# A linear-attention and binary-convolution kernel: token-major x by DMA transposes, every context in three bf16 products

### What does this kernel compute?

```python
# first layer, 8 heads of 32
xn  = (x - mean_c(x)) / sqrt(var_c(x) + 1e-5) * g + b
qkv = einsum('bchw,oc->bohw', xn, w_qkv)        # w_qkv: 768 x 64
q   = q * 32 ** -0.5
k   = softmax(k, axis=-1)                       # over the 1024 tokens
context = einsum('bhcn,bhdn->bhcd', k, v)
out = einsum('bhcd,bhcn->bhdn', context, q)
x   = einsum('bchw,oc->bohw', out, w_out) + b_out + xn
# second layer
y   = conv3x3(sign(x), sign(W))                 # padding 1
x   = (y - mean_bhw(y)) * gamma / sqrt(var_bhw(y) + 1e-5) + beta + x
```

### What does the change do?

The DMA queue on SP transposes each image of S (128 x 1024 bf16) into XTS, which now holds all 8 images; the PE transposes of x, their copies on ACT and DVE, and the float32 tile XT are gone. A transpose waits for its image's stacking DMAs and for the constant rows, and stands in the SP queue between the stacking DMAs of one pair and those of the next. Every image's context is now made of bf16 products: x high and low against E's high part, then x high against E_lo. In a transposed tile the high and low halves of x stand in swapped order for odd images, so `context` takes half `b % 2`. Of the four groups of E_lo per image, GpSimd subtracts 4, 4, 3, 3, 3, 3, 3, 2, and DVE the rest. GpSimd's stream has the new subtractions of images 0 to 2 behind the splits of units 4, 5 and 6, of image 3 behind unit 7 and the clearing of SG's border.

```diff
@@ -37,8 +37,7 @@
     LAST = B - 1
     UZ = C + 1
     AHEAD = 4
-    SPLIT = 4
-    POOL_GROUPS = (3, 3, 3, 2)
+    POOL_GROUPS = (4, 4, 3, 3, 3, 3, 3, 2)
     MINUS_ONES = -1.0 - 0xBF80 / 2.0 ** 23
 
     SCALED = ((4,), (5,), (6, 7), (1,), (0,), (2, 3))
@@ -101,8 +100,7 @@
         x_hi = sb("x_hi", [P, PAIRS, N], bf16)
         x_lo = sb("x_lo", [P, PAIRS, N], bf16)
         S = sb("S", [P, B, N], bf16)
-        XT = sb("XT", [P, 4, CH, C])
-        XTS = sb("XTS", [P, 4, CH, 2, C], bf16)
+        XTS = sb("XTS", [P, B, CH, 2, C], bf16)
         mxp = sb("mxp", [P, HALVES, 2, NT], bf16)
         mx = sb("mx", [P, 2, 2, NT], bf16)
         E = sb("E", [P, 2, CH, HID])
@@ -134,9 +132,6 @@
         def pv(n):
             return ps[:, 4 + n % 2 if n < AHEAD else 3, :]
 
-        def xt_ps(n):
-            return ps[:, 6 if n < AHEAD else 3, :]
-
         def row_ps(q):
             return ps[:, 0 if q else 7, 0:HID]
 
...
+        transposed = [sem(f"transposed{b}") for b in range(B)]
...
@@ -235,6 +224,16 @@
                 sp.dma_start(S[C + 1:P, 0, part], x_lo[1:C, 0, part]).then_inc(stacked_first[h], 16)
             sp.dma_start(S[C + 1:P, 1, :], x_hi[C + 1:P, 0, :]).then_inc(stacked[0], 16)
             sp.dma_start(S[1:C, 1, :], x_lo[C + 1:P, 0, :]).then_inc(stacked[0], 16)
+            def transpose_image(b, count):
+                sp.wait_ge(stacked[b // 2], count)
+                sp.wait_ge(s_const, 4 if b < 2 else 8)
+                sp.dma_start_transpose(XTS[:, b].rearrange("p k e c -> p k (e c)"), S[:, b, :]
+                                       ).then_inc(transposed[b], 16)
+
+            for h in range(HALVES):
+                sp.wait_ge(stacked_first[h], 32)
+            transpose_image(0, 32)
+            transpose_image(1, 32)
             for q in range(1, PAIRS):
                 wait_hi(sp, 2 * q + 1)
                 sp.dma_start(S[1:C, q * 2, :], x_hi[1:C, q, :]).then_inc(stacked[q], 16)
@@ -242,6 +241,8 @@
                 sp.wait_ge(lo_ready, 2 * q + 2)
                 sp.dma_start(S[C + 1:P, q * 2, :], x_lo[1:C, q, :]).then_inc(stacked[q], 16)
                 sp.dma_start(S[1:C, q * 2 + 1, :], x_lo[C + 1:P, q, :]).then_inc(stacked[q], 16)
+                transpose_image(2 * q, 64)
+                transpose_image(2 * q + 1, 64)
             for q in two:
                 sp.wait_ge(x1_ready, HALVES * (q + 1))
                 for d in two:
@@ -298,10 +299,13 @@
                 nc.gpsimd.tensor_tensor(x_lo[:, q, part], XN[:, q, part], x_hi[:, q, part], ALU.subtract
                                         ).then_inc(lo_ready, 1)
 
+            def split_exp(b):
+                for g in range(POOL_GROUPS[b]):
+                    pool.wait_ge(exp_ready, b * GROUPS + g + 1)
+                    e, e_hi, e_lo = exp_parts(b, g)
+                    nc.gpsimd.tensor_tensor(e_lo, e, e_hi, ALU.subtract).then_inc(elo_pool, 1)
+
             constant_rows(0, 1, 0)
-            nc.gpsimd.memset(XT[:, :, :, 0:1], -1.0).then_inc(xt_const, 1)
-            for e in two:
-                nc.gpsimd.memset(XTS[:, :, :, e, 0:1], e - 1.0).then_inc(xt_const, 1)
             constant_rows(1, PAIRS, 4)
             split_lo(0)
             split_lo(1)
@@ -315,19 +319,18 @@
             split_hi(4)
             split_square(5)
             split_lo(4)
-            nc.gpsimd.memset(SG[:, :, 0:H + 2:H + 1, :], 0.0).then_inc(sg_zeroed, 1)
-            pool.wait_ge(sg_zeroed, 1)
-            nc.gpsimd.memset(SG[:, :, :, 0:W + 2:W + 1], 0.0).then_inc(sg_zeroed, 1)
+            split_exp(0)
             for n in range(5, UNITS):
                 split_hi(n)
                 if n + 1 < UNITS:
                     split_square(n + 1)
                 split_lo(n)
-            for b in range(SPLIT, B):
-                for g in range(POOL_GROUPS[b - SPLIT]):
-                    pool.wait_ge(exp_ready, b * GROUPS + g + 1)
-                    e, e_hi, e_lo = exp_parts(b, g)
-                    nc.gpsimd.tensor_tensor(e_lo, e, e_hi, ALU.subtract).then_inc(elo_pool, 1)
+                split_exp(n - 4)
+            nc.gpsimd.memset(SG[:, :, 0:H + 2:H + 1, :], 0.0).then_inc(sg_zeroed, 1)
+            pool.wait_ge(sg_zeroed, 1)
+            nc.gpsimd.memset(SG[:, :, :, 0:W + 2:W + 1], 0.0).then_inc(sg_zeroed, 1)
+            for b in range(4, B):
+                split_exp(b)
 
             nc.gpsimd.memset(act_records[:, :, 0:1], float(len(ACT_STATS) * BANK // RECORDS)).then_inc(st_counts, 1)
             for part in ((4,), (5,), (6, 7)):
@@ -360,14 +363,6 @@
                 if n >= 2:
                     act.wait_ge(scaled, n - 1)
                 nc.scalar.activation(rstd[:, n % 2, :], lnv[:, n % 2, :], ACT.Exp, scale=-0.5).then_inc(rstd_ready, 1)
-
-            def keep_xt(n):
-                q, h = n // HALVES, n % HALVES
-                act.wait_ge(xt_done, n + 1)
-                src = xt_ps(n).rearrange("p (k d c) -> p k d c", d=2, c=C)
-                for d in two:
-                    last = nc.scalar.copy(XT[:, 2 * q + d, h * CPB:(h + 1) * CPB, 1:C], src[:, :, d, 1:C])
-                last.then_inc(xt_act, 1)
 
             def row(b, done):
                 d = b % 2
@@ -390,7 +385,6 @@
             nc.scalar.copy(w_t[:, HID:3 * HID], o_ps[0:C, :]).then_inc(wtqv_ready, 1)
             log_var(2)
             inverse_std(2)
-            keep_xt(0)
             row(0, 1)
             log_var(3)
             inverse_std(3)
@@ -440,8 +434,6 @@
                     keep_pt(b - 2)
                 exp(b, 0)
                 exp(b, 1)
-                if b < 2:
-                    keep_xt(2 * b + 1)
                 if b in (0, 2):
                     log_var(b + AHEAD)
                     inverse_std(b + AHEAD)
@@ -455,8 +447,6 @@
                     query_value_weights()
                     row(1, 2)
                 exp(b, 3)
-                if b == 0:
-                    keep_xt(2)
                 if b == 1:
                     out_weights()
                 if b + 1 < AHEAD:
@@ -553,17 +543,8 @@
                 dve.wait_ge(scaled, n + 1)
                 nc.vector.tensor_copy(x_hi[:, 0, part], XN[:, 0, part]).then_inc(hi_first, 1)
 
-            def keep_xt(n):
-                q, h = n // HALVES, n % HALVES
-                dve.wait_ge(xt_done, n + 1)
-                src = xt_ps(n).bitcast(bf16).rearrange("p (e k d c) -> p k e d c", e=2, d=2, c=C)
-                for d in two:
-                    last = nc.vector.tensor_copy(XTS[:, 2 * q + d - SPLIT, h * CPB:(h + 1) * CPB, :, 1:C],
-                                                 src[:, :, :, d, 1:C])
-                last.then_inc(xt_dve, 1)
-
             def split_exp(b):
-                for g in range(POOL_GROUPS[b - SPLIT], GROUPS):
+                for g in range(POOL_GROUPS[b], GROUPS):
                     dve.wait_ge(exp_ready, b * GROUPS + g + 1)
                     e, e_hi, e_lo = exp_parts(b, g)
                     nc.vector.tensor_tensor(e_lo, e, e_hi, ALU.subtract).then_inc(elo_dve, 1)
@@ -660,26 +641,24 @@
             normalise(5)
             half_max(1, 1, 1)
             join_max(1)
-            keep_xt(4)
 
             half_max(2, 0, 0)
             normalise(6)
             scale_r(0)
             half_max(2, 0, 1)
-            keep_xt(5)
 
             half_max(2, 1, 0)
+            split_exp(2)
             half_max(2, 1, 1)
             join_max(2)
             scale_r(1)
             normalise(7)
-            keep_xt(6)
 
             split_m(0)
             half_max(3, 0, 0)
             scale_r(2)
+            split_exp(3)
             half_max(3, 0, 1)
-            keep_xt(7)
 
             half_max(3, 1, 0)
             scale_r(3)
@@ -743,8 +722,8 @@
                     pe.wait_ge(lnv_ready, n - 1)
                 if n == AHEAD:
                     pe.wait_ge(scaled, AHEAD)
-                if n > AHEAD + 1:
-                    wait_xt(pe, n - 2)
+                if n > AHEAD:
+                    pe.wait_ge(lnv_ready, n)
                 if n <= AHEAD:
                     nc.tensor.matmul(pv(n), mean_mat[:], sq[:, n % 2, :], start=True, stop=True).then_inc(var_done, 1)
                 else:
@@ -752,29 +731,6 @@
                                      start=True, stop=False)
                     nc.tensor.matmul(pv(n), mean_bf[:], sq_lo[:, n % 2, :], start=False, stop=True
                                      ).then_inc(var_done, 1)
-
-            def transpose_x(n):
-                q, h = n // HALVES, n % HALVES
-                pe.wait_ge(lo_ready, n + 1)
-                if n == 0:
-                    pe.wait_ge(wkl_ready, 1)
-                elif n < AHEAD:
-                    wait_xt(pe, n - 1)
-                else:
-                    pe.wait_ge(lnv_ready, min(n + 2, UNITS))
-                    if n == UNITS - 1:
-                        wait_xt(pe, n - 1)
-                for k in range(CPB):
-                    chunk = slice((h * CPB + k) * P, (h * CPB + k + 1) * P)
```

(67 more changed lines are left out.)

### What did one profiled run look like?

The page is one execution under the profiler, slowest core; times in us unless marked ns, Lnnn a source line. Parts: engine busy times, 40 slices in busy tenths (PEclk is TensorE's granted clock), DMA queues, the critical chain, the costliest instruction groups (busy, mean ns, idle before and its releaser), DMA issues.

```text
span 98.3 us, 2063 instructions
## 1 busy us (share of the span) xinstructions
PE 81.6 (83%) x771; PEld 47.5 (48%) x771; DVE 62.3 (63%) x119; ACT 56.7 (58%) x110; POOL 41.6 (42%) x55
## 2 busy tenths in 40 slices
PE   4999988999999999999999999999999999100000
PEld 4923423368575457565756656767564545100000
DVE  4826787967399509546885599539717297669600
ACT  2225957788898477087691745868313296189000
POOL 6999281283295442071693391859100000006400
PEclk9999999999999999999999999999999999995555
DMA  1998013104200213000042000714400808105893
GB/s 46 306 352 311 7 53 105 53 9 122 86 3 0 68 51 100 1 0 0 0 136 81 0 0 0 168 52 83 130 7 0 198 22 183 30 0 148 257 322 127
DMA packets 4748, 8.89 MB, mean 90 GB/s; under 512 B 1430, under 2 KB 1746, under 8 KB 4740
## 3 DMA queue, kind: packets, MB, share of 16 engines
q1 hardware_dynamic: 3540, 7.46, 26.0%
q0 software_dynamic: 336, 1.05, 3.4%
q10 hardware_dynamic: 864, 0.26, 1.1%
HBM read 2.51 MB, written 2.10 MB: 47 GB/s over the span
## 4 chain that ended last, share of the span: by engine, by line
PE 70%; DVE 11%; ACT 7%; issue 4%; ACTq 1%; POOLq 1%; POOL 1%; DVEq 0%
PE ps L832 8%; PE ps L846 8%; PE ps L833 7%; PE ps L734 5%; PE ps L922 5%; PE ps L933 4%; PE ps L858 4%; PE ps L903 4%; PE ps L797 4%; DVE mx L573 4%; PE ps L973 3%; PE ps L878 3%; PE ps L885 3%; PE ps L864 2%; DVE XN L548 2%
## 5 line engine op out<-in xcount | busy, mean ns | idle before, releaser
L578 DVE TENSOR_REDUCE mxp<-ps 128x2 bf16<-128x1024 f32 x12 | 14.7, 1224 | 11.3 <-PE ps L797 11.3
L423 ACT ACTIVATE E<-ps 128x512 f32<-128x512 f32 x32 | 17.8, 596 | 3.3 <-PE ps L833 3.2
L330 POOL TENSOR_TENSOR E_lo<-E 128x512 bf16<-128x512 f32 x11 | 12.5, 1162 | 7.2 <-ACT E L423 7.1
L832 PE MATMUL ps<-wk_max,S 128*128 128x256 bf16 x64 | 15.2, 275 | 0.0
L833 PE MATMUL ps<-wk_lo,S 128*128 128x256 bf16 x64 | 15.1, 272 | 0.0
L335 POOL DMA_DIRECT2D out<-OUT x3 | 1.8, 606 | 20.2 <-DVE OUT L724 20.2
L298 POOL TENSOR_TENSOR x_lo<-XN,x_hi 128x512 bf16<-128x512 f32 x8 | 9.2, 1155 | 2.5 <-DVE x_hi L554 2.4
L352 ACT ACTIVATE sq<-ps 128x512 f32<-128x512 f32 x8 | 4.8, 603 | 8.2 <-PE ps L734 8.2
L734 PE MATMUL ps<-X,center_mat 128*128 128x512 f32 x16 | 9.4, 693 | 0.0
L287 POOL CAST x_hi<-XN 128x512 bf16<-128x512 f32 x6 | 3.7, 612 | 13.4 <-DVE XN L548 13.4
L644 DVE SCALAR_TENSOR_TENSOR X<-XN,vec,ps 128x1024 f32<-128x1024 f32 (+1 forms) x5 | 5.2, 1066 | 5.4 <-PE ps L903 5.4
(11 more groups left out here) (137 smaller groups left out, 158.9 us busy)
## 6 DMA issues: line engine op xcount, KB each, us to landing
X<-in_x SPq DMA_DIRECT2D x3, 512.0 KB, 5.0
X<-X SPq DMA_DIRECT2D x4, 256.0 KB, 3.6
X<-X SPq DMA_DIRECT2D x8, 128.0 KB, 2.3
S<-x_hi SPq DMA_DIRECT2D x7, 126.0 KB
S<-x_lo SPq DMA_DIRECT2D x7, 126.0 KB
out<-OUT SPq DMA_DIRECT2D x3, 256.0 KB, 4.0
out<-OUT POOLq DMA_DIRECT2D x3, 256.0 KB, 4.5
X<-in_x SPq DMA_DIRECT2D x2, 256.0 KB, 3.7
```

What stands on the lines that cost most here:

```text
L330: nc.gpsimd.tensor_tensor(e_lo, e, e_hi, ALU.subtract).then_inc(elo_pool, 1)
L423: nc.scalar.activation(E[:, b % 2, 2 * g:2 * g + 2, :].rearrange("p k j -> p (k j)"), kt_ps[g % 2], ACT.Exp).then_inc(exp_ready, 1)
L578: nc.vector.tensor_reduce(mxp[:, h, :, t], k_ps, AX.X, ALU.max).then_inc(max_ready, 1)
L832: nc.tensor.matmul(dst, chunk, wk_max[:, b % 2, :], start=True, stop=False)
```

### How long did it take before?

| what | value |
|---|---|
| time, median of 3 runs | 99.67 us (99.42 to 100.22) |
| span of the profiled execution (its own run has no separate time) | 98.3 us |
| PE busy | 81.6 us, 83% |
| DVE busy | 62.3 us, 63% |
| ACT busy | 56.7 us, 58% |
| GpSimd busy | 41.6 us, 42% |
| chain that ended last, share of the span | PE 70%, DVE 11%, ACT 7%, issue 4% |
| DMA over the span | 8.89 MB, mean 90 GB/s |

### Faster or slower?

The edit cost 1.4% of the run time.

| | before | after |
|---|---|---|
| time, median | 99.77 us (99.42 to 100.22) | 101.38 us (101.19 to 101.48) |
| ratio to before, 95% interval | | 1.014 (1.008 to 1.021) |
| span of the profiled execution | 98.3 us | 99.6 us (this execution took 101.41 us) |
| PE busy | 81.6 us | 78.6 us |
| GpSimd busy | 41.6 us | 55.6 us |

The change is 1.4% slower, where 98.7 us and a gain were forecast; the time lies inside the stated range, in the part kept for slow DMA transposes or a late GpSimd. PE has 3.0 us less to do and GpSimd 14.0 us more.

The account below looks back on a forecast made before the run. PE was taken to bind from about 20 us, with GpSimd binding up to image 3's context. Gains of 0.7 and 0.45 us, about 1.1 us less some tenths for unit 7, gave 98.7 us, range 96.8 to 102.5.

Parts of the forecast that it names:

- the part kept for slow DMA transposes or a late GpSimd: Slower side of the range: 101 to 102 us; chance 0.30 for slower by over 1%.
- the one on the waits: Contexts 0 to 3: low terms wait for GpSimd, absorbing PE's savings; image 3's context at about 52.3 against 53.0 us.
- 0.45 us for the last transpose: Behind context 3: PE binds as before and loses only the last transpose, 0.45 us.
- What leaves PE: PE stream: eight units' transposes 3.5 us, images 0 to 3's contexts 1.3 us; 4.8 us if nothing else binds.
- work taken from PE after 20 us moves the end: PE from about 20 us: almost no gaps, so removed work moves the end unless another engine takes over.
- The transposes behind 33 us: Later part of PE's stream: each unit's eight PE transposes removed count 0.44 us.
- GpSimd's queue: GpSimd behind unit 4's split: 16.2 us of subtractions plus about 7 us of splits, image 3's low exponentials finished at 51.6 us.
- strongest rival: DMA transposes take some 8 us, stacking of pairs 1 to 3 queues, `keys_t` starves: about 108 us; no separate chance.
- The smaller rival: DMA transposes half as bad, or GpSimd a microsecond or two behind the sum: 101 to 102 us; no separate chance.

### Why was the prediction wrong?

The changed kernel is 1.6 us slower than the one before because GpSimd received the low exponentials of images 0 to 3. PE waited 2.05 us for them at image 2, the granted clock then stayed at half for some 3 us, which cost another 1.4 us, and DVE's small operations became longer beside GpSimd, which cost 0.9 us ahead of image 0's context. With those subtractions left out and everything else of the change in place, the kernel took 96.49 us, against 101.38 with them and 99.77 before.

The step that failed is the one on the waits. The forecast let the low products of images 0 to 3 wait for GpSimd at no cost beyond PE's own savings, with image 3's E_lo, finished at 51.6 us, as the only thing that counts, so that context 3 ends at 52.3 us, 0.7 us sooner than before. GpSimd finished it at 52.0 us on the clock of the trace before (52.4 in its own), but context 3 ended at 54.5 us: the wait came at image 2, the slower clock came behind it, and PE reached image 3's low products 1.9 us after their input was ready. Behind context 3 the forecast's 0.45 us for the last transpose held: 0.5 us was regained there.

- **What leaves PE.** The forecast took 3.5 us of transposes and 1.3 us of float32 products off PE, 4.8 us if nothing else bound. With all of it gone and the subtractions for images 0 to 3 left out, the kernel was 3.2 us faster than before, so this term was too large as a gain. Five of the transposes, 2.2 us, stood ahead of image 0's context, unit 0's at 15.6 us even ahead of the 20 us from which PE was said to bind. With the subtractions left out they brought 0.8 us there (18.9 instead of 19.7 us behind the first key product), since DVE's chain of maxima and normalisations then ended last. The statement that work taken from PE after 20 us moves the end was wrong for this stretch: PE's busy share hid a second chain that was almost as long.
- **DVE beside GpSimd.** The forecast had no term for this. In the changed kernel image 0's context began at 19.8 us, 0.9 us later than without the subtractions, and PE had gaps of 0.75, 0.29 and 0.63 us, all for DVE: a sum of one column took 0.96 instead of 0.16 us and the join of two maxima 0.65 instead of 0.16 us while GpSimd subtracted. With every PE transpose kept and the subtractions added, that context began at 20.6 instead of 19.7 us, again 0.9 us later.
- **The transposes behind 33 us.** They counted with 0.44 us each. DMA transposes for images 4 to 7 alone, the rest as before, took 98.55 us, 1.2 us less than before, as 3 x 0.44 says. Here the reasoning held.
- **GpSimd's queue.** That it would bind was forecast, and image 3's low part came only 0.4 us later than forecast. That closeness was partly luck: the 14 subtractions took 14.6 us instead of 16.2, and GpSimd stood idle for 2.05 us that the sum did not have. I worked out the queue only for its last image and only as a sum of durations. Its 1.90 us of idle time ahead of unit 7's square came while image 2's exponentials were ready, and image 2's low part was made only by 47.5 us. A wait at image 2 isn't absorbed by one at image 3: at the full clock PE needs 5.4 us from image 2's low products to image 3's (4.37 and 1.01 us in the kernel with the filled wait), which leads from 47.5 to 52.9 us, past the 52.4 us at which image 3's low part was ready. Even with the clock held up by filler matmuls in the wait, the kernel took 100.07 us, no gain over before. This is the first half of the 2.7 us that the forecast was short, with DVE's 0.9 us in it.
- **The clock.** The forecast let PE wait at no cost beyond the wait. With 36 matmuls whose result nobody reads put into the wait the clock stayed at the full level from 48 to 52 us, where it had been 0.57, and the time fell by 1.3 us. That is the second half. Both traces of the changed kernel show the fall; a trace of the kernel with PE transposes and the same 2.05 us wait doesn't, so it doesn't follow every such wait.
- **The DMA transposes as the danger.** The forecast's strongest rival was slow transposes at 8 us. They landed in 3.1 to 4.9 us, and no PE wait was for one. A loss of the same size appears without any DMA transpose: with only the bf16 contexts and GpSimd's work added to the kernel before, the time was 101.26 us. The smaller rival named beside it, GpSimd a microsecond or two behind the sum, gave 101 to 102 us. Its number was met, its mechanism was not: GpSimd was 0.4 us behind the sum, and the loss came from the order of its queue, the clock and DVE.
- **What repairs it.** Giving DVE two groups each of images 1, 2 and 3 brought 98.38 us; a third group of image 2 on DVE, its second group of image 3 placed later, and image 3's two subtractions moved into GpSimd's idle time ahead of unit 7 brought 98.01 us, with no PE wait for GpSimd; 24 matmuls whose result nobody reads in the two early gaps brought 97.59 us, against 98.28 us without them on the same chip. There the clock behind the gaps stayed at 1.00 instead of 0.56. The two sets of times overlap, so the 0.7 us is the difference of two medians of six, with a trace of each that shows the clock as its cause. How much of this was in the changed kernel itself, whose two profiled executions show no fall near 33 us, stays open.

### What carries over to other kernels?

When work moves to an engine with idle time, lay out its queue item by item: when each input is ready, what stands ahead of it and what that waits for, and compare the finish of every item, not just the last, with the time at which the bounding engine asks for it. A short wait of PE can be charged with the clock behind it too; here 2.05 us of waiting cost 3.4 us, and in one other trace the same wait was followed by the full clock. Work added to GpSimd can lengthen DVE's operations, so a chain of DVE that ends close to PE's must be checked as well; here that cost 0.9 us. And removing work from PE pays in full only where no second chain ends at nearly the same moment: of 2.2 us of early transposes at most 0.8 us was gained, and the late ones of equal size brought their full time.

### What did the runs show of the hardware?

DVE operations whose inputs both lie in SBUF became longer while GpSimd subtracted, the smallest ones (128x1 and 128x4) too. The timeline of DVE before, where GpSimd's x_lo runs from 27.9 to 29.1 us:

```profile
27.99 1.08 DVE L616 TENSOR_TENSOR vec<-vec 128x1 f32<-128x1 f32 x1
29.11 0.16 DVE L619 TENSOR_TENSOR vec<-vec 128x1 f32<-128x1 f32 x1
...
32.47 0.16 DVE L584 TENSOR_TENSOR mx<-mxp 128x4 bf16<-128x4 bf16 x1
```

After, where GpSimd works without a break from 27.4 to 33.1 us:

```profile
27.87 0.71 DVE L597 TENSOR_TENSOR vec<-vec 128x1 f32<-128x1 f32 x1
28.62 0.96 DVE L600 TENSOR_TENSOR vec<-vec 128x1 f32<-128x1 f32 x1
...
30.64 0.67 DVE L538 TENSOR_TENSOR XN<-ps,rstd 128x512 f32<-128x512 f32 x1
31.23 1.21 DVE L559 TENSOR_REDUCE mxp<-ps 128x2 bf16<-128x1024 f32 x1
32.48 0.65 DVE L565 TENSOR_TENSOR mx<-mxp 128x4 bf16<-128x4 bf16 x1
```

The first sum of one column stands beside GpSimd in both kernels and is long in both. The second took 0.96 instead of 0.16 us, and the join of two maxima 0.65 instead of 0.16 us; the reduction and the product that read PSUM kept their 1.2 and 0.7 us beside the same GpSimd work. In the kernel without the subtractions the second sum and the join took 0.16 us again and image 0's context came 0.9 us sooner. GpSimd pays too: in the kernel with the groups shared its x_lo took 1.60 instead of 1.16 us while DVE subtracted. The Trainium skill ("GPSIMD Engine Reference", section 1, Specifications) says that GpSimd shares its SBUF interface with VectorE and contends with its instructions that have two SBUF inputs; the traces agree.

A DMA transpose of 128 x 1024 bf16 within SBUF held the issuing queue for 1.25 to 1.33 us, against 0.70 us for a stacking DMA, and landed 3.1 to 4.9 us after its issue.
